# Ten spare products per attention batch on TensorE, placed before its wait for the normalized rows

## The edit

In every step that has both a batch t - 2 and a batch t + 1 (t = 2 to 30, 29 steps), TensorE issues ten more products, of 128 by 128 weights with 512 columns in float16, after the rank products and ahead of its wait for `xn2`. They write the PSUM bank `t0`, whose last content (the transposed inputs of batch t + 1) has been read by then, which the added wait on `acts_ready` makes sure of; nothing reads what they write. The next writer of the bank is the next step's transposes.

```diff
+SPARE_MM = 10
...
                     ins = pe.matmul(rank_ps, ones[:], msum[1 - par][:], start=False, stop=True)
                     if not live(t - 2, NB):
                         ins.then_inc(lr_mm, 1)
+                if live(t - 2, NB) and live(t + 1, NB):
+                    pe.wait_ge(acts_ready, t + 2)
+                    for _ in range(SPARE_MM):
+                        pe.matmul(t0, wa[0][:, WV, 0, 0:P], acts[1 - par][0][:].rearrange("p n k -> p (n k)"),
+                                  start=True, stop=True)
                 b = t - 2
                 if live(b, NB):
                     pe.wait_ge(xn2_ready, b + 1)
```

## The computation

```python
D_MODEL, HEAD_NUM, D_K, F, E, TOP_K, SHARED_SCALE, EPS = 256, 16, 16, 1024, 8, 2, 0.1, 1e-9

def _L0_xattn_ref(query, key, value, w_q, b_q, w_k, b_k, w_v, b_v, w_o, b_o):
    q = proj(query, w_q, b_q)      # y = x @ w.T + b, split into heads
    k = proj(key, w_k, b_k)
    v = proj(value, w_v, b_v)
    scores = jnp.einsum('bhqd,bhkd->bhqk', q, k) / jnp.sqrt(jnp.float32(D_K))
    attn = jax.nn.softmax(scores, axis=-1)
    out = jnp.einsum('bhqk,bhkd->bhqd', attn, v)
    out = out.transpose(0, 2, 1, 3).reshape(B, -1, HEAD_NUM * D_K)
    return out @ w_o.T + b_o

def _moe_forward(x3, Wg, W1, b1, W2, b2, Ws1, bs1, Ws2, bs2):
    probs = jax.nn.softmax(x @ Wg, axis=-1)
    vals, idx = jax.lax.top_k(probs, TOP_K)
    weights = vals / (jnp.sum(vals, axis=-1, keepdims=True) + EPS)
    cw = jnp.zeros((T, E), dtype=x.dtype).at[jnp.arange(T)[:, None], idx].set(weights)
    act = jax.nn.silu(jnp.einsum('th,ehf->tef', x, W1) + b1)
    y = jnp.einsum('tef,efh->teh', act, W2) + b2
    shared = jax.nn.silu(x @ Ws1 + bs1) @ Ws2 + bs2
    return jnp.einsum('te,teh->th', cw, y) + SHARED_SCALE * shared

# x, ctx: (32, 128, 256) float32
x = x + jnp.tanh(g_xattn[0]) * _L0_xattn_ref(_layernorm(x), ctx, ctx, ...)
x = x + jnp.tanh(g_ffn[0]) * _L0_ffn_ref(_layernorm(x), ...)
```

## Baseline

| | before |
|---|---|
| median of 3 runs | 1176.83 us (1176.7 to 1177.04) |
| profiled execution's own time | 1177.05 us |
| its span | 1175.2 us |
| granted TensorE clock, mean | 0.894 |
| TensorE busy (products) | 950.1 us, 81% |
| VectorE busy | 667.1 us, 57% |
| ScalarE busy | 637.3 us, 54% |
| GpSimd busy | 317.4 us, 27% |

### Its profile

How to read it: one execution, slowest core, us unless ns; L and a number is a source line. 1 busy time by engine, 2 the same in 40 slices (tenths; PEclk the granted TensorE clock), 3 DMA queues, 4 the chain that set the end, 5 groups by cost and what they waited for, 6 DMA issues and landing times.

```text
span 1175.2 us, 31229 instructions
## 1 busy us (share of the span) xinstructions
PE 950.1 (81%) x10109; PEld 834.2 (71%) x10110; DVE 667.1 (57%) x1475; ACT 637.3 (54%) x1505; POOL 317.4 (27%) x440
## 2 busy tenths in 40 slices
PE   3676667777776666640999999999999998999997
PEld 2566666666565555520898998999899897888886
DVE  4788888888888888843333323323323332455455
ACT  2766666666666666620655555554554553544542
POOL 5234444444444444330000000000000002445443
PEclk9778787777788888855999999999999999999999
DMA  4333222233223222115211111111111112333333
GB/s 137 106 111 98 95 92 84 97 98 98 94 93 98 86 95 96 46 54 184 65 56 45 45 54 46 43 54 53 36 54 54 43 37 89 103 106 124 118 107 100
DMA packets 84089, 96.71 MB, mean 82 GB/s; under 512 B 9416, under 2 KB 77648, under 8 KB 84048
## 3 DMA queue, kind: packets, MB, share of 16 engines
q1 hardware_dynamic: 73296, 75.01, 20.1%
q0 software_dynamic: 6144, 16.79, 4.4%
q10 hardware_dynamic: 4608, 4.37, 1.2%
HBM read 60.74 MB, written 35.39 MB: 82 GB/s over the span
## 4 chain that ended last, share of the span: by engine, by line
PE 43%; DMA 4%; DVE 3%; issue 1%; SPq 1%; ACT 1%; ACTq 1%; POOL 0%; DVEq 0%; POOLq 0%
PE ps L82 14%; PE ps L84 14%; PE ps L83 14%; DMA xg<-xnt_dram 2%; PE ps L1119 1%; DMA out<-og 1%; DMA b_sb<-in_b 1%; DVE og L1083 1%; SPq L882 0%; DVE cg L1080 0%; DVE cg L1075 0%; ACTq L924 0%; SPq L867 0%; ACT a L966 0%; ACT a_h L972 0%
## 5 line engine op out<-in xcount | busy, mean ns | idle before, releaser
L943 ACT ACTIVATE a<-ps,b_sb 128x256 f32<-128x256 f32 x312 | 130.5, 472 | 159.1 <-PE ps L84 156.6
L402 ACT ACTIVATE p<-ps,mx 128x128 f32<-128x128 f32 x512 | 142.9, 390 | 120.0 <-DVE mx L483 120.0
L82 PE MATMUL ps<-xbt_h,w_h 128*128 128x256 f16 x624 | 171.0, 274 | 3.4 <-DVE xbt_l L1035 3.4
L83 PE MATMUL ps<-xbt_l,w_h 128*128 128x256 f16 x624 | 170.9, 274 | 0.0
L84 PE MATMUL ps<-xbt_h,w_l 128*128 128x256 f16 x624 | 170.8, 274 | 0.0
L82 PE MATMUL ps<-w_h,a_h 128*128 x624 | 170.1, 273 | 0.1
L83 PE MATMUL ps<-w_l,a_h 128*128 x624 | 170.1, 273 | 0.0
L84 PE MATMUL ps<-w_h,a_l 128*128 x624 | 170.1, 273 | 0.0
L908 POOL COPY ig<-pos_all 128x1 uint32 (+1 forms) x64 | 8.7, 178 | 515.3 <-DMA ydisp<-og 451.5
L1035 DVE TENSOR_TENSOR xbt_l<-ps,xbt_h 128x512 f16<-128x512 f32 x39 | 27.0, 692 | 207.9 <-ACT xbt_h L948 207.9
L1039 DVE TENSOR_TENSOR a_l<-a,a_h 128x2048 f16<-128x2048 f32 x39 | 89.4, 2293 | 83.8 <-ACT a_h L952 83.8
(11 more groups left out here) (193 smaller groups left out, 2894.4 us busy)
## 6 DMA issues: line engine op xcount, KB each, us to landing
stage<-in_w SPq DMA_DIRECT2D x32, 512.0 KB, 3.5
xb<-xdisp SPq DMA_DIRECT2D x39, 256.0 KB, 2.6
ydisp<-og SPq DMA_DIRECT2D x39, 256.0 KB, 2.2
xs<-in_x SPq DMA_DIRECT2D x32, 128.0 KB, 2.1
cs<-in_ctx SPq DMA_DIRECT2D x32, 128.0 KB, 2.1
xr<-in_x SPq DMA_DIRECT2D x32, 128.0 KB, 2.1
x_dram<-x SPq DMA_DIRECT2D x32, 128.0 KB, 3.4
xnt_dram<-xnt SPq DMA_DIRECT2D x32, 128.0 KB, 1.7
```

The costliest lines, as they stand in the source:

```text
L82: eng.matmul(out, stationary[0], moving[0], start=start, stop=False)
L83: eng.matmul(out, stationary[0], moving[1], start=False, stop=False)
L402: ins = act.activation(p[par][:, n, :], ps[:, g, i * P:(i + 1) * P], ACT.Exp, bias=mx[par][:, n:n + 1])
L943: ins = act.activation(a32[:, f * R:(f + 1) * R], h_ps(f), ACT.Silu, scale=1 / WSCALE, bias=b1_sb[:, bass.ds(own_e * FB + f, 1)])
```

## Measured

Faster: a run takes 0.78% less time than it did.

The kernel with the ten spare products takes 1167.66 us (median of 4 runs, 1166.17 to 1168.58) against 1176.76 us (4 runs, 1175.99 to 1177.04). The ratio is 0.9922, with a 95% interval of 0.9905 to 0.994: it is 9.1 us faster. The forecast was 1169 us.

A forecast was written before the change was run, and what follows sets the result against it. The prediction took VectorE's order of work, not TensorE, to bound the attention stage. 29 steps times 0.27 us saved is 8 us; 1176.8 less 8 gives about 1169 us, range 1160 to 1181 us.

The forecast's parts named there:

- VectorE's order of work sets the step and TensorE counts only through links: Attention stage: in a 15.59 us step VectorE is busy 13.11 us, TensorE 11.10 us; TensorE changes count only by moving links.
- The price of the products: Wait for normalized rows, 3.08 to 3.72 us: ten products cost 2.2 us at full clock, 4.3 us at half.
- the spare products keep the clock up or bring it back: Attention stage, clock 0.80: in most steps the clock stays at or returns to full during the spare products.
- The sizes: Attention stage: half the steps save some 0.4 us, the others 0.15 us; 29 times 0.27 us is 8 us.
- the expert stage doesn't change: Expert stage, clock 0.99: no change in time was expected.
- The strongest way to be slower: Wait: half clock persists, transposes 1.2 us late in half of 29 steps, 17 us, 1194 us; slower by over 0.2%: 0.21.

## Looking back

### Why the prediction was right, and what it had wrong

Measured: ten spare products in TensorE's wait make the kernel 9.1 us faster, 1167.66 us, where 1169 us were forecast with a range of 1160 to 1181. The main cause is TensorE's granted clock in the attention stage. With the products it is 0.92 (from 60 to 520 us), without them 0.80. It is the products' activity that raises it: with the same ten instructions, waits and weight loads but 16 columns each instead of 512, the clock stayed at 0.80 and the kernel took 1176.26 us, the time of the kernel before. The time is gained where VectorE and ScalarE wait for results of TensorE: the two transposes of the normalized rows took 0.68 or 0.69 us in 17 of 22 steady steps before, and at most 0.44 us in all 29 steps with spare products; the mean step went from 15.42 to 15.10 us.

- **That VectorE's order of work sets the step and TensorE counts only through links.** It held. The half of a step from VectorE's writing of the low part of q to GpSimd's next normalization took 7.78 to 7.80 us in the four steps measured, at mean clocks of 0.78 and 0.89; only the links in which VectorE or ScalarE wait for TensorE moved. At its best a step is 15.04 us, with VectorE busy for 12.8 to 12.9 us of it, and a further rise of the clock doesn't shorten it: steps of 15.04 us are found at a mean clock of 0.89 and at 1.00 alike.
- **The price of the products: 2.2 us at the full clock, fitting into the wait.** Where they began at the full clock they took 2.32 us with their tail, which is 0.215 us from one to the next (2.32 less the last one's 0.38 us, over nine), and left 1.55 us. In the Trainium skill, the page "TensorE: Matmul & The Clock Gate", section "Back-to-back issue gap", has N / 2.4 + 2.5 ns at the full clock, for the gap of an isolated product, which is an estimate of 0.216 us for 512 columns; the trace agrees. The same section gives about 131 ns for 512 columns in a stream of weight loads and products; these ten have a weight load each, and the measured 0.215 us doesn't bear that figure out.
- **That the spare products keep the clock up or bring it back.** For the transposes right behind them it held in all 29 steps; later in the step it held in most, not in all. Of 22 steady steps 17 are 15.04 or 15.05 us long, two 15.16 or 15.17 us, and three 15.35 to 15.40 us, because the half clock falls on the products for q and k, for which ScalarE then waits 0.60 to 0.65 us. The same mean clock of 0.89 is found in a step of 15.04 us and in one of 15.37 us: where the slow stretch lies decides, not how long it is. That the clock goes by how busy TensorE has lately been is also said in the Trainium skill, on the page "TensorE: Matmul & The Clock Gate", section "What's actually happening", and the trace agrees: 0.80, 0.87 and 0.93 from 60 to 510 us with none, five and ten products.
- **The sizes: 0.4 us for one half of the steps and 0.15 us for the other, 8 us in all.** The forecast took two steps, of 15.59 and 15.17 us, for the two kinds. Over 22 steps the longer kind had a mean of 15.56 us and the shorter one of 15.29 us (15.06 to 15.43 us), and the best step after is 15.04 us, so that 0.52 and 0.25 us were to be had. The first was short because it took only what the transposes lose, 0.4 us, and the later links (the logits, q and k) give about 0.1 us more; the second because the one step read was among the shorter of its kind, and in 6 of that kind's 11 steps, too, the transposes were at the half clock. The steps that still catch the half clock take 0.06 us of the mean back: it went from 15.42 to 15.10 us, 0.32 us where 0.27 us were forecast. The attention stage ends 9.5 us earlier.
- **That the expert stage doesn't change.** Nearly: its span from the first product on is 0.3 us longer and the passage from the attention stage to it 0.8 us, which is why the two profiled spans differ by 8.4 us and not by 9.5. That the forecast came within 1.4 us owes something to luck: the attention stage gained 1.5 us more than the 8 us forecast, and the 1.1 us lost behind it, which the forecast put at nothing, took most of that back.
- **The strongest way to be slower: products that start at the half clock and run over the rows' arrival.** Half of its condition came about with ten, its cost didn't. In three of the 22 steady steps the ten did start at the half clock and took 3.25 to 3.45 us, but the clock came back within them, and the wait's 1.55 us of margin was just enough: the transposes started in time and the steps took 15.04 or 15.05 us. With twenty, 1191.8 us, the margin was gone: in a step whose spare products began at the half clock the transposes came 2.06 us late and the step was 2.00 us longer, while a group wholly at the full clock made them 0.44 us late and the step 0.38 us longer.

What remains open: why some steps with ten products still catch the half clock, and why TensorE's waits for the shared expert's rows in the expert stage differ between the kernels (11.3 us in all with no spare products, 13.1 with five, 11.7 with ten and 14.5 with twenty, one profile of each). That stage, from its first product to the end, took 0.3, 2.2 and 4.4 us longer with ten, five and twenty than in the kernel before. Nor were numbers between five and ten, or ten and twenty, tried.

### What to carry to other kernels

An engine that isn't the bottleneck can still be worth speeding up where the bottleneck waits for it in short links: here 0.3 us per step was to be had, although TensorE was idle for over a quarter of the step. Filling a long wait of TensorE with useless but wide products raised its granted clock here; as many products of 16 columns didn't. The filling has to end before what the wait is for, also when it starts at the half clock: with twenty products, transposes that came 2.06 us late made the step 2.00 us longer. What the clock is worth has to be read over many steps, not one or two, and the stages behind have to be looked at too.

### What the runs showed of the hardware

- Ten products of 16 columns, with ten full weight loads, left the clock of the attention stage at 0.80; ten of 512 columns moved it to 0.92 (0.93 from 60 to 510 us), five to 0.87 (from 60 to 510 us).
- Cutting the wait to 1.55 us is no warrant for the full clock. With ten spare products that is what the wait for the rows leaves idle in most steps, and stretches at 0.50 still come, even while TensorE is continuously busy: from 342 to 343 us it was busy for the whole microsecond, at half the clock.
- In the expert stage, where TensorE is busy without a break for hundreds of microseconds at 1.00, one wait of 4.2 to 4.4 us for a DMA was followed by a stretch at 0.50 in every kernel (991 to 993 us before the change, 983 to 985 us after it). With twenty spare products a second wait there, of 2.85 us, was followed by half clock too; with none, ten or five the same wait was 1.06, 1.37 or 2.01 us, and the clock stayed at 1.00.
